# Outer attention: exponents of the first scores, turned by transposing DMAs

**Trace summary.** How to read it: one execution, slowest core, us unless ns; L and a number is a source line. 1 busy time by engine, 2 the same in 40 slices (tenths; PEclk the granted TensorE clock), 3 DMA queues, 4 the chain that set the end, 5 groups by cost and what they waited for, 6 DMA issues and landing times.

```text
span 2239.0 us, 37866 instructions; the slowest of 8 cores (2223.4 to 2239.0 us)
## 1 busy us (share of the span) xinstructions
PE 2015.4 (90%) x14544; PEld 980.4 (44%) x14544; DVE 1019.6 (46%) x1859; ACT 846.8 (38%) x1323; POOL 862.0 (38%) x1019
## 2 busy tenths in 40 slices
PE   2799999998689998999779999889998999779998
PEld 1345555544345544444334444445554444334443
DVE  1355655554688885122122211688884222223333
ACT  1355655655456664211111111456664211112211
POOL 3555566665877772111000002777672110001101
PEclk8899999999899998999889999999998999889999
DMA  9500000005030000785004541030000674006722
GB/s 172 149 11 20 20 19 12 20 20 95 29 60 13 20 17 6 110 115 78 18 10 73 78 67 34 11 57 11 23 17 16 103 117 73 15 28 130 153 65 98
DMA packets 81051, 122.24 MB, mean 55 GB/s; under 512 B 5948, under 2 KB 55740, under 8 KB 80880
## 3 DMA queue, kind: packets, MB, share of 16 engines
q0 software_dynamic: 59440, 72.83, 21.8%
q1 hardware_dynamic: 21440, 46.99, 6.3%
HBM read 167.47 MB, written 16.78 MB: 82 GB/s over the span
## 4 chain that ended last, share of the span: by engine, by line
PE 64%; DVE 17%; POOL 7%; DMA 6%; issue 2%; ACT 2%; SPq 1%; POOLq 0%; DVEq 0%
PE pX L1017 7%; PE pJ L787 6%; PE pJ L927 4%; DVE cols L1300 4%; PE pJ L1017 4%; PE pJ L997 4%; PE pJ L998 3%; PE pS L997 3%; PE tbf L998 3%; PE pS L998 3%; PE pX L998 3%; PE pX L997 3%; PE tr L997 3%; DMA h2B<-x_sb 3%; POOL cols L520 2%
## 5 line engine op out<-in xcount | busy, mean ns | idle before, releaser
L502 POOL DMA_DIRECT2D w1bf<-w1p x44 | 40.0, 909 | 530.6 <-PE tbf L998 502.8
L1130 ACT ACTIVATE i_pt<-pX 128x768 bf16<-128x768 f32 (+2 forms) x232 | 159.2, 686 | 200.5 <-PE pX L881 188.3
L1300 DVE TENSOR_REDUCE cols<-pS 128x2 f32<-128x768 f32 (+2 forms) x232 | 184.1, 793 | 77.5 <-PE pS L855 72.3
L1017 PE MATMUL pX<-w2bf,geglu 128*128 128x512 bf16 x880 | 203.3, 385 | 0.0
L1427 DVE SCALAR_TENSOR_TENSOR geglu<-pX,b1a_sb,gelu 128x512 bf16<-128x512 f32 x88 | 62.0, 746 | 252.8 <-PE pX L998 252.8
L1249 DVE TENSOR_REDUCE cols<-pS 128x2 f32<-128x768 f32 (+2 forms) x128 | 115.1, 899 | 136.0 <-PE pS L721 123.1
L511 POOL TENSOR_SCALAR cols<-cols 128x1 f32<-128x1 f32 x96 | 18.3, 190 | 350.5 <-DVE cols L1352 174.1
L1194 ACT ACTIVATE gelu<-pS,b1g_sb 128x512 f32<-128x512 f32 (+1 forms) x88 | 55.7, 683 | 245.8 <-PE pS L998 245.8
L1017 PE MATMUL pJ<-w2bf,geglu 128*128 128x512 bf16 (+1 forms) x528 | 124.5, 390 | 26.8 <-DVE x_sb L1442 26.8
L1194 ACT ACTIVATE gelu<-pJ,b1g_sb 128x512 f32<-128x512 f32 x88 | 55.7, 684 | 235.5 <-PE pJ L998 235.5
L997 PE MATMUL pJ<-ln2T,w1bf 128*128 128x512 bf16 x352 | 136.3, 387 | 6.6 <-DVE ln2T L1395 4.3
(11 more groups left out here) (192 smaller groups left out, 4291.1 us busy)
## 6 DMA issues: line engine op xcount, KB each, us to landing
w1bf<-w1p POOLq DMA_DIRECT2D x40, 1024.0 KB, 9.9
w2bf<-w POOLq DMA_DIRECT2D x42, 256.0 KB, 10.9
x_scratch<-x_sb SPq DMA_DIRECT2D x16, 512.0 KB, 3.2
x1b<-x_scratch SPq DMA_DIRECT2D x16, 512.0 KB, 5.3
h2B<-x_sb SPq DMA_DIRECT2D x32, 254.0 KB
out<-x_sb SPq DMA_DIRECT2D x15, 512.0 KB, 2.9
i_wqkv<-wqkv POOLq DMA_DIRECT2D x2, 3072.0 KB, 25.4
x_sb<-x SPq DMA_DIRECT2D x1, 4096.0 KB, 18.7
```

What stands on the lines that cost most here:

```text
L1017: last = pe.matmul(ps[:, 0:512], B.gg[0:kw, (ii * NHT + kk) * 128:(ii * NHT + kk) * 128 + 128], B.w2[0:kw, kk * D + n * 512:kk * D + n * 5 ...
L1130: act.activation(bass.AP(IB[e // NT].pt[n % 3], 0, [[768, 128], [384, 2], [1, w]]), bass.AP(pX, 0, [[1024, 128], [512, 2], [1, w]]), AF.Ex ...
L1300: dve.tensor_reduce(i_mxp[e % 2][u % 2][:, u // 2 * 2:u // 2 * 2 + 2], bass.AP(pS, 0, [[1024, 128], [512, 2], [1, w]]), AX.X, ALU.max)._wa ...
```

**Starting point.**

| what | value |
|---|---|
| time, median of 3 runs | 2324.94 us (2238.62 to 2469.26) |
| the profiled execution's own time | 2240.54 us |
| its span on the slowest core | 2239.0 us |
| spans of the 8 cores | 2223.4 to 2239.0 us, granted TensorE clock 0.962 to 0.968 |
| busy share of the span, TensorE / VectorE / ScalarE / GpSimd | 90% / 46% / 38% / 38% |
| chain that ended last, by engine | TensorE 64%, VectorE 17%, GpSimd 7%, DMA 6% |

**Computes.**

```python
def _L0_attn_ref(x, ...):                # outer attention: 16 heads of 64, window 256
    q = rmsnorm(proj(wq_w, wq_b), qn_w)
    k = rmsnorm(proj(wk_w, wk_b), kn_w)
    v = proj(wv_w, wv_b)
    allowed = (i[None, :] <= i[:, None]) & (i[:, None] - i[None, :] < WINDOW)
    scores = jnp.einsum('bhqd,bhkd->bhqk', q, k) * HEAD_DIM ** (-0.5)
    scores = jnp.where(allowed[None, None], scores, -jnp.inf)
    attn = jax.nn.softmax(scores, axis=-1)
    out = jnp.einsum('bhqk,bhkd->bhqd', attn, v)
    return out.transpose(0, 2, 1, 3).reshape(b, l, d) @ wo_w.T + wo_b
...
x = x + _layernorm(_L0_attn_ref(_layernorm(x), ...))
x = x + _layernorm(_L0_ffn_ref(_layernorm(x), ...))   # two inner layers
```

**Patch.** The second scores (`keyed`), their mask, the splitting of the maxima and the turns m0 and m1 are gone. The first scores go to pS and pX in turn, the maxima are stored negated, and ScalarE takes the exponents from them with the maximum as its bias: one activation for each head, so two for a pair, into new buffers `o_p` with queries on the partitions. A transposing DMA for each pair on SyncE's queue turns `o_p` into `o_pt`; `weigh` waits for that DMA. Scores are now made three phases ahead of their weighing. Keys and values keep four tiles instead of six, queries two instead of three. The loads of x beyond the first two tiles and the stores of x to scratch move from SyncE's queue to GpSimd's.

```diff
...
-    o_khT = ar("o_khT", (128, 8 * 768), BF16, 92416)
-    o_qhT = [ar(f"o_qhT{i}", (128, D), BF16, 104704 + i * 2048) for i in range(3)]
-    o_v = ar("o_v", (128, 6 * 1040), BF16, 110848)
-    o_pt = [ar(f"o_pt{i}", (128, 768), BF16, 123328 + i * 1536) for i in range(3)]
...
+    o_khT = ar("o_khT", (128, 8 * 512), BF16, 91904)
+    o_qhT = [ar(f"o_qhT{i}", (128, D), BF16, 100096 + i * 2048) for i in range(2)]
+    o_v = ar("o_v", (128, 4 * 1040), BF16, 104192)
+    o_pt = [ar(f"o_pt{i}", (128, 768), BF16, 112512 + i * 1536) for i in range(4)]
+    o_p = [ar(f"o_p{i}", (128, 768), BF16, 118656 + i * 1536) for i in range(3)]
...
-    TURNS = {0: ("kT", 1), 2: ("oT", -1), 3: ("m1", 0), 5: ("lnT", 3), 6: ("m0", 1), 7: ("qT", 2)}
+    TURNS = {0: ("kT", 1), 2: ("oT", -1), 5: ("lnT", 3), 7: ("qT", 2)}
...
+    def scored(it, p):
+        return (it, p + 2) if p < 6 else (it + 1, p - 6)
...
             sp.dma_start(t[:], dram[n]).then_inc(D_const, 16)
         load_x(1)
-        sp.wait_ge(D_wO[1], 16)
-        load_x(2)
-        sp.wait_ge(D_wO[2], 16)
-        load_x(3)
-        sp.wait_ge(D_wO[3], 16)
-        load_x(4)
...
-        for t in range(NT):
-            sp.wait_ge(oG_x, t + 1)
-            if t >= 2:
-                sp.wait_ge(D_x1[t % 2], 16 * (t // 2))
-            sp.dma_start(d_x1[:, t * D:(t + 1) * D], xt(t)).then_inc(D_x1[t % 2], 16)
...
+        def turn_weights(t, pr):
+            n, m = window(t)[1], 8 * t + pr
+            sp.wait_ge(oA_e, m + 1)
+            if m >= 4:
+                sp.wait_ge(oP_av, m - 3)
+            sp.dma_start(bass.AP(o_pt[m % 4], 0, [[768, 128], [128, 2 * n], [1, 128]]), o_p[m % 3][:, 0:2 * n * 128],
+                         transpose=True).then_inc(D_pt[m % 4], 16)
...
+        for it in range(-1, NT):
...
+            for p in range(8):
+                t, pr = scored(it, p)
+                if ok(t):
+                    turn_weights(t, pr)
...
+        def load_x(g):
+            a, z = XG[g]
+            pool.dma_start(bass.AP(x_sb, a * D, [[NT * D, 128], [D, z - a], [1, D]]),
+                         dram["x"][a * 128:z * 128, :].rearrange("(n p) d -> p n d", p=128)).then_inc(D_x[g], 16)
...
-            if p == 1 and ok(it):
-                split(it, 1)
...
                 pool.tensor_tensor(xt(it - 2), xt(it - 2), o_ao[:], ALU.add)._wait_ge(
                     oA_po, it - 1).then_inc(oG_x, 1)
+                pool.wait_ge(oG_x, it - 1)
+                if it >= 4:
+                    pool.wait_ge(D_x1[it % 2], 16 * ((it - 2) // 2))
+                pool.dma_start(d_x1[:, (it - 2) * D:(it - 1) * D], xt(it - 2)).then_inc(D_x1[it % 2], 16)
...
-            if p == 5 and ok(it + 1):
-                split(it + 1, 0)
...
-                pool.memset(bass.AP(o_v, 64, [[6 * 1040, 128], [65, 96]]), 1.0)
+                pool.memset(bass.AP(o_v, 64, [[4 * 1040, 128], [65, 64]]), 1.0)
...
+            else:
+                load_x(k + 1)
...
-            if k in ("m0", "m1"):
-                pe.wait_ge(oG_m, 2 * t + 1 + (k == "m1"))
-                pe.transpose(tbf[:, 0:128], nm[k == "m1"][:], id16[:]).then_inc(oP_T, 1)
-                return
...
         def scores(t, pr):
...
-            runs = [(0, min(nk, 6 - k0 % 6))]
+            m = 8 * t + pr
+            ps = (pS, pX)[m % 2]
+            runs = [(0, min(nk, 4 - k0 % 4))]
...
-            if t or pr:
-                pe.wait_ge(oV_s, 8 * t + pr)
+            if m >= 2:
+                pe.wait_ge(oA_e, m - 1)
...
-                    ko = pr * 768 + (k0 + a) % 6 * 128
-                    last = pe.matmul((simP, simX)[hh][:, a * 128:z * 128], o_qhT[t % 3][hp:hp + 64, pr * 128:pr * 128 + 128],
-                                     o_khT[hp:hp + 64, ko:ko + (z - a) * 128], start=(a == 0), stop=False)
+                    ko = pr * 512 + (k0 + a) % 4 * 128
+                    pe.matmul(ps[:, hh * 512 + a * 128:hh * 512 + z * 128],
+                              o_qhT[t % 2][hp:hp + 64, pr * 128:pr * 128 + 128],
+                              o_khT[hp:hp + 64, ko:ko + (z - a) * 128], start=(a == 0), stop=False)
             for hh in range(2):
...
-        def keyed(t, pr):
-            k0, nk = window(t)
-            mx = mT[pr // 4]
-            if t or pr:
-                pe.wait_ge(oA_e, 8 * t + pr)
-            if pr % 4 == 0:
-                pe.wait_ge(*turned["m%d" % (pr // 4), t])
...
         def weigh(t, pr):
             k0, nk = window(t)
-            pe.wait_ge(oA_e, 8 * t + pr + 1)
+            m = 8 * t + pr
+            pe.wait_ge(D_pt[m % 4], 16 * (m // 4 + 1))
...
-                    vo = (k0 + c) % 6 * 1040 + h * 65
-                    po = hh * 384 + c * 128
-                    last = pe.matmul(tr32[:, co:co + 65], o_pt[(8 * t + pr) % 3][:, po:po + 128], o_v[:, vo:vo + 65],
+                    vo = (k0 + c) % 4 * 1040 + h * 65
+                    po = (hh * nk + c) * 128
+                    last = pe.matmul(tr32[:, co:co + 65], o_pt[m % 4][:, po:po + 128], o_v[:, vo:vo + 65],
...
-            t, pr = (it + 1, p - 1) if p else (it, 7)
+            t, pr = scored(it, p)
             if ok(t):
                 scores(t, pr)
-            if ok(it):
-                keyed(it, p)
...
         def exponent(t, pr):
-            n = window(t)[1] * 128
-            m = 8 * t + pr
+            n, m = window(t)[1] * 128, 8 * t + pr
             if m >= 3:
-                act.wait_ge(oP_av, m - 2)
-            act.activation(bass.AP(o_pt[m % 3], 0, [[768, 128], [384, 2], [1, n]]),
-                           bass.AP(pX, 0, [[1024, 128], [512, 2], [1, n]]), AF.Exp)._wait_ge(oP_x, m + 1).then_inc(oA_e, 1)
+                act.wait_ge(D_pt[(m - 3) % 4], 16 * ((m - 3) // 4 + 1))
+            for hh in range(2):
+                ins = act.activation(o_p[m % 3][:, hh * n:hh * n + n], (pS, pX)[m % 2][:, hh * 512:hh * 512 + n],
+                                     AF.Exp, bias=o_mx[t % 2][:, 2 * pr + hh:2 * pr + hh + 1])
+                if hh == 0:
+                    ins._wait_ge(oV_s, m + 1)
+            ins.then_inc(oA_e, 1)
...
-            if ok(it):
-                exponent(it, p)
...
+            t, pr = scored(it, p)
+            if ok(t):
+                exponent(t, pr)
...
-                dst, gain = bass.AP(o_qhT[t % 3], 0, [[D, 128], [128, 8], [1, 128]]), qn_eff
+                dst, gain = bass.AP(o_qhT[t % 2], 0, [[D, 128], [128, 8], [1, 128]]), qn_eff
             else:
-                dst, gain = bass.AP(o_khT, t % 6 * 128, [[6144, 128], [768, 8], [1, 128]]), kn2[:]
+                dst, gain = bass.AP(o_khT, t % 4 * 128, [[4096, 128], [512, 8], [1, 128]]), kn2[:]
...
         def maxima(t, pr):
-            n = window(t)[1] * 128
-            dve.tensor_reduce(o_mx[t % 2][:, 2 * pr:2 * pr + 2], bass.AP(pS, 0, [[1024, 128], [512, 2], [1, n]]),
-                              AX.X, ALU.max)._wait_ge(oP_s, 8 * t + pr + 1).then_inc(oV_s, 1)
+            n, m = window(t)[1] * 128, 8 * t + pr
+            dve.tensor_reduce(o_mx[t % 2][:, 2 * pr:2 * pr + 2],
+                              bass.AP((pS, pX)[m % 2], 0, [[1024, 128], [512, 2], [1, n]]),
+                              AX.X, ALU.max, negate=True)._wait_ge(oP_s, m + 1).then_inc(oV_s, 1)
...
-            t, pr = (it + 1, p - 1) if p else (it, 7)
+            t, pr = scored(it, p)
             if ok(t):
                 maxima(t, pr)
...
```

More of the change, by code:

```diff
@@ L84, in build @@
     din("mask_s", (128, 384), BF16)
-    din("mask_t", (128, 256), BF16)
     din("qn2", (128, 1))
@@ L143, in build @@
     o_ms = ar("o_mask_s", (128, 384), BF16, 91136)
-    o_mt = ar("o_mask_t", (128, 256), BF16, 91904)
-    o_khT = ar("o_khT", (128, 8 * 768), BF16, 92416)
-    o_qhT = [ar(f"o_qhT{i}", (128, D), BF16, 104704 + i * 2048) for i in range(3)]
-    o_v = ar("o_v", (128, 6 * 1040), BF16, 110848)
-    o_pt = [ar(f"o_pt{i}", (128, 768), BF16, 123328 + i * 1536) for i in range(3)]
-    o_ob = ar("o_ob", (128, D), BF16, 127936)
-    o_oT = ar("o_oT", (128, D), BF16, 129984)
-    o_ao = ar("o_ao", (128, D), F32, 132032)
+    o_khT = ar("o_khT", (128, 8 * 512), BF16, 91904)
[3 more added lines that the diff above has]
+    o_p = [ar(f"o_p{i}", (128, 768), BF16, 118656 + i * 1536) for i in range(3)]
+    o_ob = ar("o_ob", (128, D), BF16, 123264)
+    o_oT = ar("o_oT", (128, D), BF16, 125312)
+    o_ao = ar("o_ao", (128, D), F32, 127360)
     def inner_bufs(l, wqkv, wo, khT, v, qhT, xb, xa, xs, f, sq, t, h, ob, oT, rot, ab, qs, pt):
@@ L214, in build @@
     o_rn = [col(520, 16), col(536, 16)]
-    o_rden, o_r1, o_r2 = col(552, 4), col(560, 8), col(568, 8)
+    o_rden = col(552, 4)
     o_mx = [col(576, 16), col(592, 16)]
@@ L254, in build @@
         sem("oA_" + n) for n in ("pj", "sq", "ln", "T", "e", "po", "nx")]
-    oG_ln, oG_cl, oG_q, oG_k, oG_m, oG_po, oG_x, oG_y, G_const, G_self = [
-        sem("oG_" + n) for n in ("ln", "cl", "q", "k", "m", "po", "x", "y", "const", "self")]
```

(76 more changed lines are left out.)

**Effect.** The kernel now needs 1.1% less time.

| | before | after |
|---|---|---|
| time, median of 4 runs each | 2281.78 us (2238.11 to 2469.26) | 2214.33 us (2212.74 to 2397.17) |
| span of the profiled execution | 2239.0 us | 2213.1 us |
| ratio, 95% interval | 1 | 0.989 (0.9862 to 0.9919) |
| a tile in the steady part of the outer attention (mean of the ten steps from tile 2 to 12) | 30.8 us | 27.3 us |
| start of the last outer turn (of `o_oT`) | 560.9 us | 539.3 us |

The medians lie further apart than the ratio, which leaves disturbed runs out. By the ratio the change gains 1.1%, and by the two spans 26 us, where 90 were forecast.

What follows compares the result with a forecast made beforehand. The prediction took TensorE to set the pace of the outer attention, provided the transposing transfers keep up. 2240 us less 108 for removed columns plus 20 handed back gave about 2150 us, range 2120 to 2400.

Steps and rivals of the forecast that it cites:

- What is removed: Outer attention on TensorE: second scores and turns of maxima, 23% of a pair's columns, 7.2 us a tile, up to 108 us.
- What is handed back: Outer attention: some 20 us of the 108 us expected back, for the k chain, ScalarE's exponents and the score buffers.
- second exponent: ScalarE in the outer attention: two exponents per pair, one reason for the 20 us, with no size of its own.
- two score buffers: Outer attention: only two buffers for scores, one reason for the 20 us, with no size of its own.
- The forecast's three reasons: Outer attention: k's chain with less time to hide in, two exponents per pair, only two score buffers; together some 20 us.
- Its chain of k: Outer attention, k projection to its turn: fewer microseconds to hide in, one reason for the 20 us, without own size.
- The transposing transfers: SyncE's queue, one per pair: must keep up with one every 2.95 us; estimates for one were 0.75, 1.2 or 5.0 us.
- The forecast's strongest way to slower: Transposing transfers take 5.0 us each: 640 us for 128 against 493 for the stage, about 2390 us; slower overall 0.34.

**Why the forecast had the direction and a third of the size.**

The main cause: the change takes 23% of TensorE's columns out of the outer attention, but only half of that became time, because a loop of waits through GpSimd's work for a token tile (128 tokens) needs 27.3 us where TensorE's columns need 23.6, and a fifth was lost again at the end of the stage to a collision of transfers. With GpSimd's two powers (2.92 us each in a tile, on the way to q's and k's inverse roots) replaced by products of 0.22 us and nothing else changed, a tile fell from 27.3 to 24.6 us, TensorE was 96% busy and the time was 0.9695 of before instead of 0.989, some 42 us less.

- What is removed: right. Counted in columns, a tile should fall from 30.8 to 23.6 us, up to 108 us over the stage. The kernel with the short power came to 24.6, 6.2 of these 7.2 us.
- What is handed back: the step that failed. The forecast put it at 20 us, on ScalarE's second exponent, two score buffers and a chain from k's projection to its turn with less time to hide in, and added up rows for none of them. 82 us were handed back (108 less 26). Some 55 are the steady loop: 27.3 less 23.6, in about fifteen tiles; 20 are the stall at the end, below; some 7 are not accounted for.
- The steady loop. From one x add on GpSimd to the next it is 26.5 us in the tile read. 14.4 of them run from that add (2.4 us) over the store's issue, the clip of q, ScalarE's square and VectorE's sums of it, q's power (2.9) and product (1.9) and the clip of k to the end of ScalarE's square of k. The other 12.1 begin with the exponents in ScalarE's list behind that square, which free TensorE's score buffer, and end with ScalarE's normalization, for which the x add waits. The chain that the profile follows back over seven tiles holds seven powers, so q's alone.
- The forecast's three reasons. Its chain of k was near the loop and not the loop: TensorE waited 17.3 us in 200 for exponents that free its score buffer, and the same list shows no wait of its for k's product, which k's turn needs. The score buffers are where the wait arrives, not where it starts: with the short power and the same two buffers it was 1.8 us. The second exponent cost nothing: one activation for a pair, 0.81 us long, left a tile at 27.3 us.
- The order of the lists is a smaller part than it looks in the trace. Exponents ahead of the squares gave 26.2 us a tile, the clip of k ahead of q's power 27.2 at best, the store taken off GpSimd 27.3: each shortened the wait that it aimed at, and another one grew. Inner weights in pieces, store and exponents together stopped at 26.0. With the exponents ahead, the chain held both powers and both products of a tile, so behind the first loop stands a second, nearly as long.
- The transposing transfers: right that they keep up, in the steady part. The forecast's strongest way to slower took 105 ns, the mean of larger packets, for each of 768 packets of 256 bytes and came to 5.0 us for a transfer. The packets are that small, but they take 21 ns on average (300 to 400 us), so 768 of them on 16 engines are 1.0 us, and the transfer lands 2.5 us after its issue. TensorE waited for it 1.6 us in 200.
- What the forecast left out: the inner layers' first weights, 4 MB, are loaded while the last two tiles are scored. In the kernel before, the same load stands there and costs the tiles nothing to be seen, since no transfer stands on their path. Now one does for each pair of heads, and three of them landed after 18 to 29 us: one tile took 47.7 us instead of 27.4. With the same weights in pieces spread over two tiles that step was 26.5 us and the time 0.9844 of before, some 10 us less than with the change alone. A first try, whose pieces went out almost together, left 44.5 us.

The Trainium skill, "DMA: Bandwidth & Descriptors", says under "Issuing engines are not separate DMA queues" that transfers of all engines run on the same 16 DMA engines and interleave; the trace agrees, with 28.7 us for a transfer that takes 2.5 alone, though it was issued from another engine than the load.

The Trainium skill, "DMA: Bandwidth & Descriptors", under "Queues, rings and completion order", lets a DMA engine take turns between queues a packet at a time. The trace agrees. From 476 to 498 us, while both were at work, the queue of the load (q0, which also held a store of x) and that of the transposing transfers (q1) moved the same number of packets but for one (packets, MB, share of 16 engines):

```profile
...
q0 software_dynamic: 1380, 3.68, 96.2%
q1 hardware_dynamic: 1379, 0.34, 12.1%
...
```

From the same rows a packet of q0 took 245 ns and one of the transfers 31. An estimate of 48 such turns for each transposing transfer (768 packets on 16 engines) is 13 us, and two or three transfers stood in line. The first of them landed after 22.5 us. It was issued at 469.0 us, and from 468 to 474 us the load's queue moved 164 packets and the transfers' queue none; why it did not start at once is not shown.

What stays open: how the 55 us divide among the parts of the loop, since only the power was taken out by itself, and what the short power and the spaced weights give together, since no run had both.

**What to carry to other kernels.**

Before work is taken off the engine that sets the pace, add up the next loop around a tile by rows, with every engine's list in order: where it is longer than the work left to that engine, it is the new pace, and half of a saving ended there here. If a trial of another order moves the wait without moving the pace, shorten one piece of the suspected loop instead; that tells a loop from an order. And when a transfer is put on the path of every step, look for large loads that run at the same time, since they cost nothing only as long as nothing waits for a transfer.

**What the runs showed of the hardware.**

- GpSimd's power on 128x16 took 2.92 us; a product of the same shape and place took 0.22.
- A transposing DMA of 128x768 bf16 within SBUF was 1.2 us of SyncE's queue and landed 2.5 us after its issue; its packets took 21 ns on average.
- Beside a load of 4 MB from another queue the same transfer took 18 to 29 us, and beside the same load in spaced pieces at most 11.1. While both queues had work, they moved packets one for one (1,380 and 1,379 in 22 us).
